# Attention and experts on one core: prologue, maxima and expert stage in a new arrangement

## What was changed

Five things are done together.

- Loop: the maximum of a tile's two halves is combined on POOL tile by tile (before, on VectorE once a unit of four), and the reciprocal of the softmax sums becomes a power of -1 on POOL.
- Prologue: the last rotary pair (queries, block 3) is copied out by ScalarE and turned on POOL, in PSUM banks of its own; values are projected in halves between the first maxima, into other banks; keys of the second lane are moved part by part; ScalarE issues one query DMA; the first shift rows stand ahead of the copies of queries to DRAM and of the queries of later blocks.
- Last pair: exponentials after step 25 use fixed banks and a wait that is one exponential shorter; the transposes of the second norm stand a step earlier and ahead of the context, and the first group's routing exponentials stand between exponentials of the pair.
- Expert stage: the first gate and up stand ahead of the last context; two of the norms move from VectorE to ScalarE and one standardisation to POOL; the second group's exponentials are powers on POOL; the routing and the weighted sums have a new order; three PSUM banks for down-projections instead of four.
- Output: the last store is cut in two.

```diff
-DOWN = (7, 5, 6, 4)
+DOWN = (7, 5, 6)
+VB = (7, 6, 2, 0)
+def turn(k, last):
+    return 0 if last and k > LONE else k % 2
@@ sync, prologue
+            shift_rows(0, 0)
+            for lane in (0, 1):
+                query_moved(parts_q, first_head, 0, lane, 1, 1, query0_moved[1])
             query_out(2)
             query_out(3)
-            shift_rows(0, 0)
-            for n in range(1, NB):
+            shift_rows(1, 1)
+            for n in range(2, NB):
@@ gpsimd
+            def last_turned(part):
+                if part == 0:
+                    pool.wait_ge(last_copy, 1)
+                    nc.gpsimd.tensor_tensor(last_q[:, 0, :], last_q[:, 0, :], cos_sb[:, last_col],
+                                            ALU.mult).then_inc(last_turn, 1)
...
+            def combine_max(tile):
+                e, b = tile // UNIT % 2, tile % UNIT
+                pool.wait_ge(m_done, 2 * (tile + 1))
+                nc.gpsimd.tensor_scalar(m_max[:, e, b:b + 1], m_part[:, e, b, 0:1], FLT_MAX, m_part[:, e, b, 1:2],
+                                        ALU.min, ALU.max).then_inc(max_ok, 1)
             def split_max(unit, ul):
-                pool.wait_ge(max_ok, unit + 1)
+                combine_max(UNIT * unit + UNIT - 1)
+                pool.wait_ge(max_ok, UNIT * (unit + 1))
             def add_context(unit, h, j, e):
+                pool.wait_ge(ctxT_ok, unit + 1)
+                sums = ctxT[:, e, :].rearrange("p (b d) -> p b d", d=32)
+                nc.gpsimd.tensor_tensor(rs[:, e, :], sums[:, :, HD], minus_one[:], ALU.pow).then_inc(rs_ok, 1)
+            def route_powers(g):
+                nc.gpsimd.tensor_tensor(rt[:, 1, w], bases[:, 0:1].broadcast_to([P, GT * E]), rt[:, 0, w],
+                                        ALU.pow).then_inc(sig_e_pool, 1)
...
+                nc.gpsimd.tensor_tensor(rt[:, 6, w], bases[:, 1:2].broadcast_to([P, GT * E]), rt[:, 4, w],
+                                        ALU.pow).then_inc(wexp_pool, 1)
...
@@ gpsimd, loop
+                    ahead = UNIT * (unit + 2) if not last or ul < PAIR_UNITS - 2 else None
+                    if ahead is not None:
+                        combine_max(ahead)
...
                     add_part(unit, ul % 2, 0)
+                        combine_max(ahead + 1)
                     add_part(unit, ul % 2, 1)
+                        combine_max(ahead + 2)
@@ scalar, last pair
+                        if last and k == PAIR - 2 and i == 2:
+                            route_sigmoid_exp()
+                        if last and k == PAIR - 1 and i == 1:
+                            route_weight_exps()
@@ vector, prologue and loop
-            for i in range(NB + 1, 2 * NB):
+            for i in range(NB + 1, 2 * NB - 1):
                 rotary(i)
-                        invert_sums(unit - 1, (ul + 1) % 2)
-                    if k % UNIT == 0 and after:
-                        combine_max(unit + 1, ul + 1)
@@ tensor, prologue
-                one, two = (0, 1) if i % 2 == 0 else (2, 3)
+                one, two = (4, 5) if i == 2 * NB - 1 else (0, 1) if i % 2 == 0 else (2, 3)
...
-                    if tile > 0:
+                    if 1 <= tile <= 2:
+                        if half == 0:
+                            pe.wait_ge(rope, NB + 1 + tile)
+                        project_values(tile + 1, 2 * half, 2 * half + 2)
+                    elif tile > 2:
                         spin(SPIN)
@@ tensor, last pair and expert stage
+                            early = 1 if last and k > LONE + 1 else 0
+                            pe.wait_ge(p_done, NB * step - 1 + half - (early if half == 0 else 0))
...
-                    if last and k == 30:
+                    if last and k == 29:
                         logits(0)
                         logits(1)
...
             gate_up(0)
+            context(H // 2 - 1, PAIR - 1, H * NT, SPARE, True)
             gate_up(1)
             pe.wait_ge(sig_in, 1)
-            logits(2)
+            second_transpose(2)
             down(0)
-            gate_up(2)
-            second_transpose(3)
-            down(1)
-            gate_up(3)
-            logits(3)
-            down(2)
-            for n in range(4, NB * E):
+            for n in range(2, NB * E):
                 gate_up(n)
+                if n == 4:
+                    second_transpose(3)
+                if n == 5:
+                    pe.wait_ge(hT2_ok, NB)
+                    logits(2)
+                    logits(3)
                 down(n - 1)
```

More of the change, by code:

```diff
@@ L51, with exp_bank, exp_slot @@
 SET_E = 4 * 16
-POOL_REST = (0, 1, 2, 5, 6, 7)
-DVE_REST = (3, 4)
+POOL_REST = (0, 1, 2, 3, 5, 6, 7)
+VB = (7, 6, 2, 0)
 ORDER = [(1, 0), (1, 1), (1, 2), (1, 3), (0, 0), (0, 1), (0, 2), (0, 3)]
 LOGITS = 4
-DOWN = (7, 5, 6, 4)
+DOWN = (7, 5, 6)
+ZONE_WIDTH = 0.1
+FALLBACK_WIDTH = 0.3
 GROUPS = 2
 GT = NT // GROUPS
[L61 to L68, removed]
+def turn(k, last):
+    return 0 if last and k > LONE else k % 2
+def exp_bank(t, half, lane):
+    return 1 + 2 * half if lane else 2 * ((t + half) % 2)
+def exp_slot(t, half, lane):
+    return 3 * half if half == lane else 1 + (t + half) % 2
 def key_tile(g, half, lane):
@@ L238, in adaln_block @@
         sig_e = sem("sig_e")
+        sig_e_pool = sem("sig_e_pool")
+        wexp_pool = sem("wexp_pool")
+        bases_ok = sem("bases_ok")
+        silu_table = sem("silu_table")
+        mean2_ok = sem("mean2_ok")
         wexp_in = sem("wexp_in")
@@ L339, in _ @@
             first_head = slice(0, HD)
[L340 to L344, removed]
+            sp.wait_ge(pad_ok, 5)
+            split_done(1)
+            keys_moved(parts_k, first_head, 0, 2, keys0)
+            for n in range(2):
+                for part, done in enumerate((part1, part2, part3)):
+                    sp.wait_ge(done, 3 + n)
+                    first_keys(n, 3, part)
+            first_queries(0, (2,))
             for lane in (0, 1):
@@ L372, in pair @@
                 for ul in range(PAIR_UNITS):
-                    if not last or ul < PAIR_UNITS - 1:
+                    if (not first or ul > 0) and (not last or ul < PAIR_UNITS - 1):
                         shift_rows(PAIR_UNITS * p + ul + 1, ul + 1)
@@ L392, in _, with result_out @@
             pair(H // 2 - 1, last=True)
-            for i in range(NB):
-                t = slice(i * TPB, (i + 1) * TPB)
-                sp.wait_ge(comb_ok, TPB * E * (i + 1))
+            def result_out(first, end, combined):
+                t = slice(first, end)
+                sp.wait_ge(comb_ok, combined)
                 sp.dma_start(out[0].rearrange("(t p) d -> p t d", p=P)[:, t, :], o_sb[:, t, :]).then_inc(y_ok, 16)
-            sp.wait_ge(y_ok, 16 * NB)
+            for i in range(NB - 1):
+                result_out(i * TPB, (i + 1) * TPB, TPB * E * (i + 1))
+            result_out(NT - 4, NT - 2, NT * E - 2)
+            result_out(NT - 2, NT, NT * E)
+            sp.wait_ge(y_ok, 16 * (NB + 1))
         @block.gpsimd
         def _(pool):
-            pads = [(mhalf[:], -0.5), (zeros[:], 0.0), (m_split[:], 0.0),
+            pads = [(mhalf[:], -0.5), (minus_one[:], -1.0), (zeros[:], 0.0), (m_split[:], 0.0),
                     (held[:].bitcast(F32), MINUS_ONES), (v_head[:], 0.0), (v_head[:, :, :, HD:HD + 1], 1.0)]
@@ L511, in _ @@
             head_values(0, 0)
+            for tile in range(UNIT - 1):
+                combine_max(tile)
             split_max(0, 0)
@@ L521, in _ @@
             pool.wait_ge(xb_ok, NB)
+            for tile in range(UNIT, 2 * UNIT - 1):
+                combine_max(tile)
             def scale_down():
@@ L532, in second_rstd, with last_standard @@
                 nc.gpsimd.tensor_tensor(rstd[:, t], var_e[:, t], mhalf[:, t], ALU.pow).then_inc(rstd2_ok, 1)
+            def last_standard():
+                pool.wait_ge(mean2_ok, 1)
+                pool.wait_ge(rstd2_ok, NB)
+                for t in range(NT - TPB, NT):
+                    nc.gpsimd.tensor_scalar(z_sb[:, t, :], x_sb[:, t, :], neg_mean[:, t:t + 1], rstd[:, t:t + 1],
+                                            ALU.add, ALU.mult).then_inc(z2_ok, 1)
+            def route_powers(g):
+                w = slice(g * GT * E, (g + 1) * GT * E)
+                pool.wait_ge(bases_ok, 2)
+                pool.wait_ge(sig_in, g + 1)
+                nc.gpsimd.tensor_tensor(rt[:, 1, w], bases[:, 0:1].broadcast_to([P, GT * E]), rt[:, 0, w],
+                                        ALU.pow).then_inc(sig_e_pool, 1)
+                pool.wait_ge(wexp_in, g + 1)
+                nc.gpsimd.tensor_tensor(rt[:, 6, w], bases[:, 1:2].broadcast_to([P, GT * E]), rt[:, 4, w],
+                                        ALU.pow).then_inc(wexp_pool, 1)
+                pool.wait_ge(wexp_pool, 1)
+                nc.gpsimd.tensor_tensor(rt[:, 5, w], rt[:, 6, w], rt[:, 6, w], ALU.mult).then_inc(wexp_pool, 1)
+                pool.wait_ge(wexp_pool, 2)
```

(145 more changed lines are left out.)

159 lines of the change are left out of this document (87 added, 72 removed).

## The computation

```python
h = layernorm(x) * (1 + ca) + sa
q, k, v = h @ Wq + bq, h @ Wk + bk, h @ Wv + bv      # 16 heads of 8
q, k = q * cos + rotate_half(q) * sin, k * cos + rotate_half(k) * sin
ctx = softmax(q @ k.T / sqrt(8)) @ v
x = x + ga * ctx
h = layernorm(x) * (1 + cb) + sb
inh = sigmoid(h @ Wr / temperature)                   # (2048, 8)
w = exp(-abs(inh - 1/e) / 0.1) * in_zone(inh)
fb = exp(-abs(inh - 1/e) / 0.3) of the two best experts, normalised
w = normalise(fb where sum(w) < 1e-8, else w)
x = x + gb * sum_e w[:, e] * ((silu(h @ Wg[e]) * (h @ Wu[e])) @ Wd[e])
```

## Where the time went without the edit

| | |
|---|---|
| median of 3 runs | 838.01 us (836.39 to 845.6) |
| the profiled execution's own time | 832.73 us |
| its span | 830.9 us |
| TensorE matmul busy | 804.3 us, 97% |
| VectorE busy | 758.2 us, 91% |
| ScalarE busy | 613.3 us, 74% |
| POOL busy | 211.2 us, 25% |
| the row-maximum reductions, 512 of 1213 ns | 600.7 us |
| the exponentials, 1024, neighbours overlapping | 528.8 us |
| granted TensorE clock, mean | 0.994 |

### Its profile

How to read it: one execution, slowest core, us unless ns; L and a number is a source line. 1 busy time by engine, 2 the same in 40 slices (tenths; PEclk the granted TensorE clock), 3 DMA queues, 4 the chain that set the end, 5 groups by cost and what they waited for, 6 DMA issues and landing times.

```text
span 830.9 us, 34639 instructions
## 1 busy us (share of the span) xinstructions
PE 804.3 (97%) x14903; PEld 462.7 (56%) x14906; DVE 758.2 (91%) x1148; ACT 613.3 (74%) x1356; POOL 211.2 (25%) x650
## 2 busy tenths in 40 slices
PE   7799999999999999999999999999999999989897
PEld 3235555555555555555555555555555555555564
DVE  7889999999999999999999999999999999577866
ACT  4428888888888888888888888888888888723121
POOL 6632223222222222222222222222222222310000
PEclk9999999999999999999999999999999999999999
DMA  5342014101010101010101010101010100000000
GB/s 187 69 131 53 21 44 96 44 21 43 21 44 20 44 20 43 20 44 21 44 20 44 20 44 20 43 21 43 21 44 21 43 21 3 3 1 14 0 13 26
DMA packets 24974, 31.14 MB, mean 37 GB/s; under 512 B 9570, under 2 KB 20580, under 8 KB 23972
## 3 DMA queue, kind: packets, MB, share of 16 engines
q1 hardware_dynamic: 23664, 28.20, 12.7%
q10 hardware_dynamic: 1156, 0.72, 0.3%
HBM read 23.14 MB, written 4.19 MB: 33 GB/s over the span
## 4 chain that ended last, share of the span: by engine, by line
PE 90%; DVE 6%; issue 2%; ACT 2%; DMA 0%; POOL 0%; POOLq 0%; DVEq 0%; ACTq 0%
PE ps L1218 34%; PE ps L1169 32%; PE ps L1122 14%; PE ps L1270 2%; PE ps L1256 2%; PE ps L1257 2%; PE ps L1066 1%; DVE o_sb L993 1%; ACT probs L658 1%; PE ps L1039 1%; PE ps L1075 1%; DVE probs L762 0%; DVE z_sb L722 0%; DVE probs L767 0%; DMA x_sb<-_attn_hidden_states_dram 0%
## 5 line engine op out<-in xcount | busy, mean ns | idle before, releaser
L802 DVE TENSOR_REDUCE m_part<-ps 128x1 f32<-128x1024 f32 x512 | 600.7, 1213 | 21.2 <-PE ps L1122 17.1
L658 ACT ACTIVATE probs<-ps 128x512 f32<-128x512 f32 x1024 | 528.8, 602 | 107.5 <-PE ps L1218 107.5
L1122 PE MATMUL ps<-moved,held 24*128 24x512 bf16 x3072 | 410.6, 377 | 0.5 <-DVE m_part L802 0.5
L1218 PE MATMUL ps<-moved,held 25*128 25x512 bf16 x3072 | 376.4, 376 | 0.8 <-ACT probs L658 0.8
L1169 PE MATMUL ps<-probs,v_head 128*32 128x128 f32 x8192 | 277.6, 276 | 1.7 <-ACT probs L658 0.4
L1169 PEld LDWEIGHTS ps<-probs,v_head 128*32 128x32 f32 x8192 | 209.0, 110 | 116.7 <-ACT probs L658 105.9
L1218 PEld LDWEIGHTS ps<-moved,held 25*128 25x128 bf16 x3072 | 146.0, 92 | 124.2 <-ACT probs L658 34.7
L497 POOL TENSOR_TENSOR acc<-acc,pv_part 128x128 f32<-128x128 f32 x192 | 87.5, 456 | 205.0 <-ACT pv_part L649 205.0
L1122 PEld LDWEIGHTS ps<-moved,held 24*128 24x128 bf16 x3072 | 106.8, 92 | 51.3 <-DVE m_part L802 15.9
L504 POOL TENSOR_TENSOR ctx_n<-ctxT,rs 128x32 f32<-128x32 f32 x64 | 15.3, 240 | 260.1 <-DVE rs L831 260.1
L676 ACT ACTIVATE sg<-ps 128x512 f32<-128x512 f32 x32 | 18.9, 597 | 65.9 <-PE ps L1257 65.8
(11 more groups left out here) (128 smaller groups left out, 310.8 us busy)
## 6 DMA issues: line engine op xcount, KB each, us to landing
moved<-q_parts_scratch SPq DMA_DIRECT2D x30, 288.0 KB
moved<-k_parts_scratch SPq DMA_DIRECT2D x30, 144.0 KB
moved<-mTs SPq DMA_DIRECT2D x256, 1.5 KB
held<-q_parts_scratch SPq DMA_DIRECT2D x120, 24.0 KB
k_parts_scratch<-parts_k SPq DMA_DIRECT2D x1, 1536.0 KB, 5.4
q_parts_scratch<-parts_q SPq DMA_DIRECT2D x4, 384.0 KB, 3.3
held<-k_parts_scratch SPq DMA_DIRECT2D x30, 48.0 KB
x_sb<-_attn_hidden_states_dram SPq DMA_DIRECT2D x4, 256.0 KB, 4.8
```

Source lines behind the costliest of these rows:

```text
L658: nc.scalar.activation(probs[:, NB * k % PSLOTS + exp_slot(k, half, lane), :], ps[:, exp_bank(k, half, lane), :], ACT.Exp, scale=SCALE).th ...
L802: nc.vector.tensor_reduce(m_part[:, mu // UNIT % 2, mu % UNIT, half:half + 1], ps[:, bank:bank + 2, :].rearrange("p a n -> p (a n)"), AX_X ...
L1122: ins = mm(ps[:, MB + 2 * half + lane - 2, :], held[row:row + BLOCK, b, mu % NT * P:(mu % NT + 1) * P], lanes_m(b)[row:row + BLOCK, g, hal ...
L1218: ins = mm(ps[:, exp_bank(k, half, lane), :], held[row:row + ROWS_E, b, kt * P:(kt + 1) * P], lanes_e(b)[row:row + ROWS_E, j, part, :], st ...
```

## Forecast, written ahead of the run

VectorE looks full in the loop, but the ring of exponential, context matmuls and scores also sets the pace. Gains of 4 us in the loop, 5 in the prologue and 9 at the end sum to 18, giving 820 us, range 811 to 830.

## On the chip

Change in run time: -1.4%.

The changed kernel takes 827.69 us (median of 4 runs, 826.24 to 828.97) against 839.24 us (4 runs, 836.39 to 845.6) of the kernel before; the ratio is 0.9857, 95% interval 0.9817 to 0.9897. The profiled execution took 826.81 us with a span of 825.0 us. The kernel before had 832.73 us under the profiler, less than in any of those four runs; a run's time goes with the mean TensorE clock it was granted (of 19 later runs of the kernel before, 833.07 us at 0.996, the median 836.90 at 0.988, 845.82 at 0.974). So the 11.5 us between the two medians are in part clock: at a mean clock of 0.988 the kernel before took 836.30 to 837.40 us in those later runs and the changed one 828.58 and 828.97, about 8 us less, and the two traces (clock 0.994 and 0.991) are 5.9 us apart. Ratios leave out slow runs, more than 1.5% above the fastest of their kernel; medians here keep them.

The account below looks back on a forecast made before the run.

Parts of the forecast that it names:

- all three terms of the sum: Whole kernel: gains of 4 us in the loop, 5 at the prologue, 9 in last pair and expert stage; 18 us.
- VectorE looks full, but a ring of exponential, context and scores sets the step: Loop: one exponential, context matmuls, then three rounds of scores also set the pace; steps without maxima still take 2.58 us.
- At most 6 us, I take 4: Loop: moving combined maxima (20.3 us) and reciprocals (10.9 us) to POOL returns at most 6 us, not 31; 4 taken.
- the floor of 2.58 us: Loop's end: three steps without maxima take 2.58 us each against 2.604, so the loop returns at most 6 us.
- The prologue gives 5 us: Prologue: reductions start about 3 us sooner, and values projected in halves remove about 2.5 us of later waits.
- Last pair and expert stage give 9 us: Kernel's end: 4 us of stall and 5 of some 10 us of late down-projection start come back through reworked routings.
- The 4 us of stall at the second routing: Expert stage: this stall within the down-projections comes back, with the second routing's powers on POOL and no table load.
- POOL's fixed order could hold the context copies: Loop: held 0.1 us a step, it pays 25 us, ends return 14, time 849 us; slower by over 1% 0.04.

## Review

### Why the prediction was right, and where its terms were not

The prediction was a gain of 18 us from 838.01, 820 us in a range of 811 to 830; measured were 827.69 us and a gain of 11.5 against the first four runs of the kernel before, of 9.2 against 19 runs, of about 8 at equal mean clock. Direction and range held, but all three terms of the sum, 4, 5 and 9 us, were too large: the traces show 1.4, 0.7 and 3.8, together 5.9. That 827.69 lies inside the range is in part luck: 838.01 less 5.9, or less 8, would have been 832 or 830. The rest goes with the clock, which the sum did not have: none of the changed kernel's four runs was granted less than 0.988, where the kernel before went down to 0.974.

**Main cause of the outcome.** The gain comes from the last pair with the expert stage and from the prologue, not from the loop. With the last pair and expert stage alone the kernel went from 837.35 to 830.43 us, with loop and prologue alone from 836.90 to 833.22. The gain stopped short chiefly because the prologue's 5.7 us (first exponential at 52.80 us, before at 58.48) were for the most part given back (4.5 us) within the first eight of the loop's 256 steps. Every fourth step TensorE needs new rows of maxima to subtract, moved in by four DMAs (the shift rows). In the changed kernel SyncE issues those of step 8 at 72.68 us, behind ten DMA issues for the next head, though the transposed maxima lay ready at 68.65; TensorE waited 3.04 us and then ran the first 4 us at 0.57 of its clock. Steps 7 and 8 took 9.7 us instead of 5.2. Moving just these four issues ahead of five of the ten brought the kernel from 827.69 to 823.34 us (4 runs each; 2.8 us by the traces).

**"VectorE looks full, but a ring of exponential, context and scores sets the step": right about VectorE.** With VectorE's reductions cut to half the columns it waited 260.6 us for TensorE in the loop, and the step stayed at 2.598 us (2.604 before). Whether the whole ring or TensorE's own work in it is the limit was not tried. Taking the two small operations off it alone gave 0.2 us a pair of heads, and a ratio of 1.0014 (0.9971 to 1.0057).

**"At most 6 us, I take 4": too large; it was 1.4 us.** The failing step is the floor of 2.58 us, read from three consecutive steps without maxima. With VectorE's reductions halved, four steps in a row take 2.59, 2.60, 2.58 and 2.62 us (means by place among the four, without steps of 2.9), and two or three steps of 2.9 us are among the 248 with or without the change. A mean over 248 steps was compared with a floor from three that held none of those; the floor over the same 248 steps is 2.598, which leaves 1.7 us in all (645.87 less 644.21).

**"The prologue gives 5 us": right at its end, wrong at the kernel's end.** The first exponential starts at 52.80 instead of 58.48 us, a little more than forecast. The step that failed is the silent one, that a lead at the start of the loop is kept. Before, SyncE's ten issues ended at 73.74 us and the maxima came at 74.33, so the queue had 0.6 us to spare; with steps 5.7 us earlier it had to be done by about 68 us, and was done at 72.63. Part of that is the change's own order: it put four copies of queries (3.58 us) behind a wait in which SyncE stands idle for 4.0 us, and so right in front of the ten. An estimate from the rows is that, sent in that idle time, they would have left TensorE no wait at step 8; this was not tried. Another 0.6 us went in step 29, where the profile shows TensorE with an unexplained issue wait of 0.52 us while SyncE loads the expert weights. It is not the prologue's: with the last pair and expert stage changed alone that step took 3.04 us too (2.58 before, 3.23 in the changed kernel), and up to 4.34 in other runs. Its cause stays open.

**"Last pair and expert stage give 9 us": 3.8 us by the traces, 6.9 us by the times of that part alone.** Down-projections do start 5.0 us sooner, as forecast. The 4 us of stall at the second routing came back by half and were spent again: TensorE's waits there were 1.63, 0.29 and 1.96 us, and are one of 2.00 us before 788.39 us, behind VectorE's second routing and the weighted sums put off for it. But the logits of the last two blocks now stand in this stretch, 1.7 us, and in this trace 1.5 us went to a lower clock behind the wait (0.72 of full from 788 to 792 us). So from the fourth to the last down-projection the stage takes 78.12 us (77.05 before); in two more traces with the same stage and the same wait the clock stayed at 1.00 and it takes 76.6. Not forecast were a loss of 2.0 us in the last steps of the pair, where transposes and logits stand closer together and the clock is at half speed from about 721 to 728 us (in the kernel before for part of 724 to 730), and a gain of 2.0 us at the very end: the next-to-last weighted sum is no longer in the way of the last (four instructions of 1.13 us behind the last down-projection, before eight of 2.35), and the last store is half as large. How the 2.0 us in the pair divide between order and clock was not tried.

**"POOL's fixed order could hold the context copies": did not happen.** POOL went from 25% to 44% busy and its power of 1.018 us stands in the chain of every unit, but most pairs of heads became shorter, 83.06 us for 83.26, not longer.

The Trainium skill, "DMA: Bandwidth & Descriptors", section "Anatomy of one DMA — SWDGE (gpsimd) path", says that DMA engines do not wait on semaphores and that a wait is made by the issuing sequencer before dispatch. The trace agrees, here for SyncE: the four issues stand in its own sequence, and data ready at 68.65 us was sent from 72.68; and while it waited from 54.29 to 58.31 us, the copies behind the wait were not sent either.

### What to carry to other kernels

When a prologue is shortened, follow the lead through the first steps of the loop: each queue with a fixed order (here SyncE, ten issues of 0.64 to 1.46 us in a row) has a time by which it can be done, and steps that come earlier than that wait for it. Put the issue that the next step needs ahead of those that are needed later, and put issues whose data is ready ahead of a wait and not behind it (here four copies, 3.58 us, behind a wait of 4.0 us). Before work is moved off an engine that looks full, compare mean with mean over the same steps, and check what else closes the loop: halving VectorE's largest work here gained 1.7 us in 646. And look at more than one trace of a stage before its microseconds are put down to the change: the same stage took 78.1 us in one and 76.6 in two others.

### What was not expected of the hardware

A short wait can cost more than itself. Time, busy, granted clock, DMA share and GB/s of TensorE's stretches in the changed kernel:

```profile
72.00:76.00 4.00, 1.02 (x32) 1.00 0.09 20
76.00:80.00 4.00, 3.94 (x56) 0.57 0.32 86
...
720.00:724.00 4.00, 4.00 (x50) 0.69 0.00 0
724.00:728.00 4.00, 4.00 (x41) 0.50 0.00 0
...
788.00:792.00 4.00, 3.61 (x12) 0.72 0.02 4
```

After the 3 us without matmuls the mean of the stretch is 0.57, most of it at the lower of the two levels, 2.4 and 1.2 GHz. Of the 4.5 us lost in steps 7 and 8 the wait itself is 3.04; the other 1.5 fall in the slower steps behind it. It is not so after every wait: the wait of 2.00 us before 788.39 us stood in three traces with the same last stage, and the stretch behind it had 0.72 in this one and 1.00 in the two others. At 720 us it falls to half without any gap: before it stand 16 logit matmuls of 8 columns in 1.9 us. What made it fall there is not shown: behind the 16 logit matmuls at 744.99 us in the same trace, and behind those at 724.32 us in the run with only loop and prologue changed, it stayed at 1.00. The Trainium skill, "TensorE: Matmul & The Clock Gate", section "HAM oscillation — how this bites in real kernels", speaks of waits that leave TensorE idle; the fall after 73 us agrees, the one at 720 us comes with the engine shown busy all the time.

The mean granted clock also parts the runs of one and the same kernel. Among the kernels with the old prologue, 16 of 68 runs had 0.981 or less (843 us and more for the kernel before); among those with the new one, 0 of 18. The old prologue leaves TensorE 4.07 us without work ahead of 32.35 us, the new one has no such gap. Behind it all four traces with the old prologue show a lower clock (0.57 to 0.68 from 32 to 36 us, and in one 0.50 from 36 to 40), and the three with the new one 1.00. That the spread of the runs comes from there is a guess: no trace of a run at 0.981 or less was taken.
